# A perceiver layer on one core: a prologue split by chunks with a buffer per x tile, and VectorE and ScalarE work moved in the last drain and the feed-forward stage

**Profile.** How to read it: one execution, slowest core, us unless ns; L and a number is a source line. 1 busy time by engine, 2 the same in 40 slices (tenths; PEclk the granted TensorE clock), 3 DMA queues, 4 the chain that set the end, 5 groups by cost and what they waited for, 6 DMA issues and landing times.

```text
span 832.2 us, 18450 instructions
## 1 busy us (share of the span) xinstructions
PE 806.0 (97%) x7414; PEld 640.1 (77%) x7414; DVE 421.0 (51%) x920; ACT 319.3 (38%) x676; POOL 363.1 (44%) x268
## 2 busy tenths in 40 slices
PE   5979899999999999999999999999998999999998
PEld 4867677777777777777787787877876778888886
DVE  5633444444444444443855587477767763545151
ACT  3223333333333333333436425354263343525140
POOL 2330734443434343446645363634355584335420
PEclk9999999999999999999999999999999999999999
DMA  7203111111111111113220010201102122243301
GB/s 266 97 4 93 50 48 47 47 47 47 47 47 47 47 47 47 47 58 103 76 78 26 27 51 2 77 26 52 51 2 77 62 95 74 99 152 102 102 1 50
DMA packets 21917, 52.42 MB, mean 63 GB/s; under 512 B 3056, under 2 KB 9328, under 8 KB 21744
## 3 DMA queue, kind: packets, MB, share of 16 engines
q1 hardware_dynamic: 21872, 51.79, 19.0%
HBM read 49.61 MB, written 2.16 MB: 62 GB/s over the span
## 4 chain that ended last, share of the span: by engine, by line
PE 88%; DVE 5%; DMA 2%; ACT 1%; issue 1%; POOL 1%; SPq 1%; POOLq 0%; ACTq 0%; DVEq 0%
PE proj L133 22%; PE proj L135 20%; PE proj L134 20%; PE quad L133 4%; PE quad L135 4%; PE quad L134 4%; PE quad L1502 2%; PE quad L1453 2%; PE tr L1485 2%; PE quad L1485 2%; PE quad L1566 1%; PE quad L1576 1%; DMA mask_raw<-in_mask 1%; DMA res<-in_ctx_main 1%; PE tr L1530 1%
## 5 line engine op out<-in xcount | busy, mean ns | idle before, releaser
L503 POOL TENSOR_TENSOR unit_lo<-raw,unit_hi 128x1024 fp32r<-128x1024 f32 x50 | 124.1, 2492 | 111.7 <-ACT unit_hi L728 111.0
L133 PE MATMUL proj<-unit_hi 128*128 128x512 f32 x384 | 158.2, 412 | 5.4 <-DVE unit_lo L1261 3.1
L135 PE MATMUL proj<-unit_hi,unit_lo 128*128 128x512 f32 x384 | 151.5, 394 | 0.0
L134 PE MATMUL proj<-unit_lo,unit_hi 128*128 128x512 f32 x384 | 151.1, 393 | 0.0
L133 PE MATMUL proj<-xt_s_hi,unit_hi 128*128 128x512 f32 x256 | 101.5, 396 | 1.1 <-DVE pr_t L1229 1.1
L134 PE MATMUL proj<-xt_s_lo,unit_hi 128*128 128x512 f32 x256 | 99.8, 390 | 0.0
L135 PE MATMUL proj<-xt_s_hi,unit_lo 128*128 128x512 f32 x256 | 99.7, 389 | 0.0
L133 PEld LDWEIGHTS proj<-unit_hi 128*128 128x128 f32 x384 | 73.0, 190 | 32.6 <-issue 14.8
L135 PEld LDWEIGHTS proj<-unit_hi,unit_lo 128*128 128x128 f32 x384 | 72.8, 190 | 16.2
L134 PEld LDWEIGHTS proj<-unit_lo,unit_hi 128*128 128x128 f32 x384 | 73.2, 191 | 13.4
L690 ACT ACTIVATE probs<-probs,exp_bias 128x257 f32<-128x257 f32 x128 | 63.5, 500 | 30.8 <-DVE exp_bias L997 30.8
(11 more groups left out here) (193 smaller groups left out, 1508.9 us busy)
## 6 DMA issues: line engine op xcount, KB each, us to landing
raw<-in_units SPq DMA_DIRECT2D x50, 512.0 KB, 3.7
res<-in_ctx_main SPq DMA_DIRECT2D x16, 768.0 KB, 4.4
x_raw<-in_x SPq DMA_DIRECT2D x8, 256.0 KB, 5.3
v_last_now<-vlast_scratch SPq DMA_DIRECT2D x64, 32.0 KB, 1.8
res<-in_x SPq DMA_DIRECT2D x2, 1024.0 KB, 6.1
out<-res SPq DMA_DIRECT2D x8, 256.0 KB, 3.3
mask_raw<-in_mask SPq DMA_DIRECT2D x16, 64.2 KB, 4.0
raw<-in_wq SPq DMA_DIRECT2D x1, 1024.0 KB, 10.9
```

The source lines that it names most:

```text
L133: pe.matmul(out, left[0], right[0], start=first, stop=False)
L134: pe.matmul(out, left[0], right[1], start=False, stop=False)
L135: return pe.matmul(out, left[1], right[0], start=False, stop=last)
L503: pool.tensor_tensor(lo[:, at, :], unit_raw[v], hi[:, at, :].bitcast(F32), ALU.subtract).then_inc(unit_ready, 1)
```

**Starting point.**

| | before |
|---|---|
| median of 3 runs | 832.85 us (832.59 to 833.15) |
| the profiled execution | 834.04 us, span 832.2 us |
| PE busy | 806.0 us, 97% |
| DVE busy | 421.0 us, 51% |
| ACT busy | 319.3 us, 38% |
| POOL busy | 363.1 us, 44% |
| chain of waits that ended last | PE 88%, DVE 5%, DMA 2%, ACT 1% |

**Reference program.**

```
x = x + cross(layernorm(x), ctx)           # 16 heads of 32; q = xn Wq, k = ctx Wk, v = ctx Wv
                                           # softmax(q k^T / sqrt(32)) v, then Wo
x = x + attn(layernorm(x))                 # 32 x 32 scores in each sequence, then Wo and a bias
x = x + ffn(layernorm(x)):
    z = z + causal_attn(rmsnorm(z) n1)
    z = z + silu(r up^T) down^T * w        # r = rmsnorm(z) n2, up 512 -> 2048
                                           # w: sum of the two largest gate weights, normalized
```

**Modification.** Prologue: the first context pair is loaded and split in three chunks, each right behind the weight chunk that it is multiplied with. The four key outputs gather in four banks chunk by chunk, ahead of the last rows. Every x tile has a raw buffer, in which it is also normalized, and its load waits for nothing. The transposes of the last two x tiles go to other banks. The value products stand earlier and the order on ScalarE and VectorE follows.

Attention, all four: ScalarE copies the first group's attention output ahead of the third exponential, and VectorE makes its low part while that exponential runs. In the last one, ScalarE's weight split stands behind the exponential, and the rows of `layer_rows` are spread over the waits for exponentials.

Feed-forward, first half: the gate weight and the four `normed` rows of the second half move from the steps j = 1 to 5 to behind the eighth up product.

```diff
+        first_key_bank = [*proj, *out_bank]
+        xt_bank = [*tr, *tr, *tr, proj[0], score_bank[0]]
-                x_raw = [sb(f"x_raw{i}", [P, D], F32, first) for i in range(HT)]
-                x_hat = [sb(f"x_hat{i}", [P, D], F32, first) for i in range(2)]
+                x_raw = [sb(f"x_raw{i}", [P, D], F32, first) for i in range(TILES)]
+            x_hat = x_raw
...
# SyncE
                 sp.dma_start(wk_raw[:, c, :], wk[:, c, :]).then_inc(wk_in[c], 16)
-            load_pair(0, 0)
+                sp.dma_start(ctx_raw[0][:, c, :], ctx_main[0, :, c, :]).then_inc((ctx_in[0], *first_in)[c], 16)
...
-            sp.wait_ge(w_lo, 4)
+            sp.wait_ge(w_lo, 6)
             load_pair(0, 1)
-            for t in range(HT, TILES):
-                sp.wait_ge(x_hat_ready, t - HT + 1)
-                load_x(t)
...
# ScalarE, attention
                 for m in range(KC):
                     copy_keys(layer, s, m)
+                    if m >= 3:
+                        high_attend(layer, s, m - 3)
+                    if m >= 1:
+                        exp(first_n + m - 1)
                     if m == 3 and (layer, s) == (1, 1):
                         high_unit(10, (0,))
-                    if m >= 1:
-                        exp(first_n + m - 1)
-                    if m >= 3:
-                        high_attend(layer, s, m - 3)
...
# ScalarE, prologue
             for c in range(CC):
                 act.wait_ge(wk_in[c], 16)
                 act.activation(wk_s[0][:, c, :], wk_raw[:, c, :], ACT.Copy).then_inc(w_hi, 1)
-            act.wait_ge(ctx_in[0], 16)
-            act.activation(ctx_s[0][0][:], ctx_raw[0][:], ACT.Copy).then_inc(first_hi, 1)
+                act.wait_ge((ctx_in[0], *first_in)[c], 16)
+                act.activation(ctx_s[0][0][:, c, :], ctx_raw[0][:, c, :], ACT.Copy).then_inc(w_hi, 1)
...
# VectorE, attention
                 for m in range(KC - 1):
                     softmax(layer, s, m)
+                    if m == 2:
+                        low_attend(layer, s, 0)
+                    elif (layer, s) == (1, 1):
+                        layer_rows(1, m)
                     softmax_end(layer, s, m)
-                    if (layer, s) == (1, 1):
-                        layer_rows(1, m)
-                low_attend(layer, s, 0)
+                    if m < 2 and (layer, s) == (1, 1):
+                        layer_rows(1, m + 2)
...
# VectorE, prologue
             for c in range(CC):
-                dve.wait_ge(w_hi, c + 2)
+                dve.wait_ge(w_hi, 2 * c + 2)
                 dve.tensor_tensor(wk_s[1][:, c, :], wk_raw[:, c, :], wk_s[0][:, c, :].bitcast(F32), ALU.subtract
                                   ).then_inc(w_lo, 1)
-            dve.wait_ge(first_hi, 1)
-            dve.tensor_tensor(ctx_s[0][1][:], ctx_raw[0][:], ctx_s[0][0][:].bitcast(F32), ALU.subtract
-                              ).then_inc(ctx_ready, 1)
+                dve.wait_ge(w_hi, 2 * c + 3)
+                dve.tensor_tensor(ctx_s[0][1][:, c, :], ctx_raw[0][:, c, :], ctx_s[0][0][:, c, :].bitcast(F32),
+                                  ALU.subtract).then_inc(w_lo if c < CC - 1 else ctx_ready, 1)
...
# VectorE, last attention and feed-forward
-            layer_rows(1, 3)
             attention(1, 1)
...
-                        if j == 1 and s == 0:
-                            gate_weight(0)
-                        if j in (2, 3, 4, 5) and s == 0:
-                            normed(2, 1, j - 2)
...
                     if f == 0 and s == 0:
+                        gate_weight(0)
+                        for tile in range(HT):
+                            normed(2, 1, tile)
                         dve.wait_ge(weight_ready, 1)
...
# TensorE, prologue
             for c in range(CC):
-                pe.wait_ge(w_lo, c + 2)
+                pe.wait_ge(w_lo, 2 * c + 2)
+                if c < CC - 1:
+                    pe.wait_ge(w_lo, 2 * c + 3)
+                else:
+                    pe.wait_ge(ctx_ready, 1)
+                for j in range(4):
+                    last = product(pe, first_key_bank[j][:], [w[:, c, j * P:(j + 1) * P] for w in wk_s],
+                                   [s[:, c, :] for s in ctx_s[0]], c == 0, c == CC - 1)
+                    if c == CC - 1:
+                        last.then_inc(k_full[j % 2], 1)
+            for c in range(CC):
                 last = product(pe, score_bank[0][:], [s[:, c, :] for s in last_s], [w[:, c, :] for w in wk_s],
                                c == 0, c == CC - 1)
             last.then_inc(last_rows_full, 1)
-            for j in range(4):
-                keys(0, 0, j)
+            pe.wait_ge(w_lo, 7)
+            values(0, 0, 0)
+            values(0, 0, 1)
+            transpose_x(0)
+            transpose_x(1)
...
+            values(0, 0, 2)
             transpose_x(2)
             transpose_x(3)
-            values(0, 0, 1)
-            pe.wait_ge(w_lo, 6)
+            for c in range(CC):
+                last = product(pe, out_bank[0][:], [s[:, c, :] for s in last_s], [w[:, c, :] for w in wv_s],
+                               c == 0, c == CC - 1)
+            last.then_inc(last_v_full, 1)
+            pe.wait_ge(w_lo, 8)
+            queries(0, 0)
             pe.wait_ge(last_k_done, 1)
-            queries(0, 0)
             queries(0, 1)
...
             transpose_x(6)
             transpose_x(7)
-            values(0, 0, 2)
             values(0, 0, 3)
```

More of the change, by code:

```diff
@@ L259, in layer_program @@
         last_in, last_zero = sem("last_in"), sem("last_zero")
-        first_hi, last_rows_full, last_rows_copied = sem("first_hi"), sem("last_rows_full"), sem("last_rows_copied")
+        last_rows_full, last_rows_copied = sem("last_rows_full"), sem("last_rows_copied")
         last_k_full, last_v_full, last_k_done, last_v_done = (
@@ L265, in layer_program @@
         mask_in = [sem(f"mask_in{i}") for i in range(2)]
-        x_in = [sem(f"x_in{i}") for i in range(HT)]
+        x_in = [sem(f"x_in{i}") for i in range(TILES)]
+        first_in = [sem(f"first_in{i}") for i in range(1, CC)]
         ctx_ready, mask_ready, k_last_ready = sem("ctx_ready"), sem("mask_ready"), sem("k_last_ready")
@@ L380, in load_x @@
             def load_x(t):
-                sp.dma_start(x_raw[t % HT][:], x_tiles[t]).then_inc(x_in[t % HT], 16)
+                sp.dma_start(x_raw[t][:], x_tiles[t]).then_inc(x_in[t], 16)
             def load_last_values(t, par):
@@ L399, in _ @@
             sp.dma_start(wq_raw, wq).then_inc(w_in[1], 16)
+            for t in range(HT, TILES):
+                load_x(t)
             load_mask(0, 0)
             load_mask(0, 1)
-            sp.wait_ge(w_lo, 4)
+            sp.wait_ge(w_lo, 6)
             load_pair(0, 1)
-            for t in range(HT, TILES):
-                sp.wait_ge(x_hat_ready, t - HT + 1)
-                load_x(t)
-            sp.wait_ge(w_lo, 6)
+            sp.wait_ge(w_lo, 8)
             for v in range(2):
@@ L667, in _, with copy_k @@
         def _(act):
-            def copy_k(t, par, j):
+            def copy_k(t, par, j, at=None):
                 q = 2 * t + par
@@ L671, in copy_k @@
                 act.wait_ge(k_full[bank], 2 * q + j // 2 + 1)
-                act.activation(k_all[par][:, j, :, 0:MAIN],
-                               proj[bank][:].rearrange("p (b n) -> p b n", b=2), ACT.Copy).then_inc(k_done[bank], 1)
+                act.activation(k_all[par][:, j, :, 0:MAIN], (proj[bank][:] if at is None else at[:])
+                               .rearrange("p (b n) -> p b n", b=2), ACT.Copy).then_inc(k_done[bank], 1)
             def copy_v(t, par, j):
@@ L706, in high_xt @@
                 at = slice((t % HT) * P, (t % HT) * P + P)
-                act.activation(x_t[0][:, :, at], tr[t % 2][:].rearrange("p (c n) -> p c n", c=KC), ACT.Copy
+                act.activation(x_t[0][:, :, at], xt_bank[t][:].rearrange("p (c n) -> p c n", c=KC), ACT.Copy
                                ).then_inc(xt_hi, 1)
@@ L814, in _ @@
                 act.activation(wk_s[0][:, c, :], wk_raw[:, c, :], ACT.Copy).then_inc(w_hi, 1)
-            act.wait_ge(ctx_in[0], 16)
-            act.activation(ctx_s[0][0][:], ctx_raw[0][:], ACT.Copy).then_inc(first_hi, 1)
+                act.wait_ge((ctx_in[0], *first_in)[c], 16)
+                act.activation(ctx_s[0][0][:, c, :], ctx_raw[0][:, c, :], ACT.Copy).then_inc(w_hi, 1)
             high_w(0, wv_raw, wv_s[0])
-            copy_k(0, 0, 1)
+            copy_k(0, 0, 1, first_key_bank[1])
+            copy_k(0, 0, 3, first_key_bank[3])
             high_w(1, wq_raw, wq_s[0])
-            copy_k(0, 0, 3)
-            for t in range(HT):
-                high_xt(t)
+            copy_v(0, 0, 0)
+            high_xt(0)
+            high_xt(1)
             act.wait_ge(last_k_done, 1)
             last_key(0, 0)
-            copy_v(0, 0, 0)
+            high_xt(2)
+            high_xt(3)
+            act.wait_ge(last_v_full, 1)
```

(66 more changed lines are left out.)

**Estimate beforehand.** TensorE, busy in 97% of the span, was taken to bound the kernel, so only its idle and slowed time could return. 832.85 - 7.0 - 1.7 - 0.8 = 823.35, say 823.5 us, range 820.0 to 828.0.

**Outcome.** Run time went down by 1.5%.

The kernel takes 820.49 us after the change (819.22 to 820.65, 4 runs) against 832.98 us before (832.59 to 833.15, 4 runs). The ratio is 0.9849, with a 95% interval of 0.9837 to 0.9862: 12.5 us faster.

The account below looks back on a forecast made before the run.

Parts of the forecast that it names:

- the three places: The prologue (first 60 us), the drain of the last attention and the feed-forward start; gains of 7.0, 1.7 and 0.8 us.
- the prologue: First 60 us: chunked context pair and a buffer per x tile shorten TensorE's idle and slowed time, 7.0 us net.
- the feed-forward rows: Start of feed-forward: moving rows from between the first up products frees VectorE for the activation; 0.8 of 1.1 us waits.
- the drain: End of the last attention: pieces moved off the softmax chain remove the gate's wait and a little more, 1.7 us.
- the sum for the prologue: Prologue: 3.1 (key products) + 3.0 (x) + 1.7 (clock) + 1.2 (last values' copy) - 1.3 - 0.7 = 7.0 us.
- the fall of the clock near 50 us: Prologue: the wait on x lowers the granted clock to 0.86 and 0.80 over ten microseconds; removing it gains 1.7 us.
- The later first product: Prologue start: the first product needs two chunks split instead of one, so TensorE starts later, a cost of 1.3 us.
- The small new waits: Prologue: VectorE carries the same work in a shorter time, so new small waits cost 0.7 us.
- The 3.0 us wait on x: Prologue: transposes wait for normalized x because its tiles share buffers; a buffer per tile removes the 3.0 us.
- The moved pieces: Last drain: a 1.06 us weight split ahead of an exponential and a 0.68 us heads subtraction move into gaps.
- The gate's wait of 1.5 us: Last drain: the gate's wait behind the softmax chain should vanish, most of the drain's 1.7 us.
- The feared way to a slower end: Prologue: late chunks leave gaps, TensorE stays at its lower clock, VectorE hands over x late; 835 us; slower: 0.02.

**Why the prediction was right, and where it was wrong.**

The prediction was 823.5 us, in a range of 820.0 to 828.0. Measured were 820.49 us: inside the range, the gain a third larger than forecast (12.5 us against 9.35). The direction and the three places were right; all three sizes were off, two too small (the prologue by 3.1 us, the feed-forward rows by 0.9 us) and one too large (the drain, by 1.0 us). That the third offsets part of the other two is luck.

**The main cause is the prologue: 10.1 us of the 12.5.** With the prologue part alone the kernel took 822.94 us, against 833.04 us for the kernel before beside it. The forecast gave it 7.0 us. Two things carry it:

- *Chunks.* The key products no longer wait 3.1 us for one large piece to be split; with the piece made whole again in the new kernel, and the last rows' products first again, it took 826.05 us, 5.6 us more. What the order alone is worth was not measured.
- *Normalized x in time.* With the old waits on x put back in the new kernel it took 824.44 us, 3.9 us more.

**The step that failed is the sum for the prologue, 3.1 us short, and its largest missing term that a trace shows is the clock at the start.** The forecast took 1.7 us for the fall of the clock near 50 us, and that was right: it is gone. It had no term for the start. TensorE starts at 1.2 GHz, where a product step takes 0.43 us instead of 0.23. Before, it made 9 products of the last rows at that pace, stood idle for 3.1 us, and made some 9 to 10 more; full speed came at 17.9 us. After, it makes 12 and has full speed at 11.7 us. About 7 steps x 0.20 us = 1.4 us. It is an estimate from two executions: in all those traced, the new start made 9 to 13 slow steps and the one with a large piece 15 to 20, so the term is uncertain by about 1 us. The Trainium skill, "TensorE: Matmul & The Clock Gate", section "What's actually happening", says that the lower rate is the default and that activity releases it; the 0.43 and 0.23 us steps agree.

**The later first product was overpriced.** The forecast charged 1.3 us because two chunks must be split first; the start moved from 6.0 to 6.3 us, 0.3 us. The small new waits were put at 0.7 us and came to 1.0. So the listed terms now give 3.1 + 3.0 + 1.7 + 1.2 + 1.4 - 0.3 - 1.0 = 9.1 us of the 10.1 measured and of the 10.5 in the traces; the last 1.0 to 1.4 us are in no row of the waits and stay unassigned.

**The 3.0 us wait on x had another cause than the one named.** The forecast put it down to shared buffers. The buffers were not what held the normalization of tile 6: it began at 45.18 us without idle time behind the two subtractions that stand ahead of it in VectorE's list. In the kernel before, this normalization took 2.65 us instead of 0.55, because GpSimd was splitting the second context pair from 39.8 to 47.5 us, and VectorE's instruction ended only behind it. One line that keeps GpSimd's split back until x is normalized, in the kernel before with its buffers as they were, brought 829.39 us against 832.95, 3.6 us. A buffer per tile, with the new order on VectorE, reaches the same by another way: all normalizations end at 35.6 us, about when the split begins (35.4 us). The two remedies act on the same wait, so their gains should not add; they were not run together.

**The last drain: the forecast gave 1.7 us, and all that was changed in the attention brought 0.7 us** (822.94 us with the prologue alone, 822.20 us with everything but the feed-forward part). The two runs' ranges overlap; by the traces the attention gains 1.2 us. Of these, 0.6 us is a wait on VectorE in the third drain and only 0.3 us stands in the last one. The moved pieces did leave the softmax's way, and a wait of 1.0 us for the heads' low part went with them. The gate's wait of 1.5 us is also gone from the trace, but not by the mechanism of the forecast: TensorE comes late to it, because its clock is at 1.2 GHz just ahead. In two executions without that fall (the old waits on x put back; GpSimd's diagonal copies put first) the wait stands there with 1.5 us. The weight split now reaches GpSimd (2.88 us) just ahead of the diagonal copies: TensorE waits 1.8 us for them, and beside a second split the softmax's multiplication takes 2.10 us (1.65 us in the kernel before, beside a split too). With the diagonal copies put first on GpSimd the kernel took 818.59 us, 1.4 to 1.9 us less. With the 0.7 us that makes 2.1 to 2.6 us in the attention, where the forecast had 1.7: what it left out is GpSimd's list.

**The feed-forward rows: the forecast gave 0.8 us, they brought 1.7 us.** With them put back the kernel took 822.20 us. The waits listed, 1.1 us, are the part that the profile books to the activation; by the starts of the products the two gaps come to 0.9 and 0.7 us, and both are gone.

The feared way to a slower end, gaps between the chunks' products, did not come: in the trace after, TensorE waits for nothing from 6.3 to 23 us.

**What to carry to other kernels.**

When one engine bounds the span, look at what it does before its clock is granted: filling an early gap pays for the gap and again for the faster steps behind it. Before moving a piece into another engine's gap, follow what it releases, on GpSimd too: a long GpSimd instruction delays the work listed behind it, and here it also held VectorE's normalizations and a multiplication of two SBUF operands. Where a VectorE instruction shows several times its usual duration, look at GpSimd's timeline at that time before you blame buffers or waits.

**What the runs showed of the hardware.**

**A VectorE instruction can be held until the GpSimd instruction beside it has ended.** With the old waits on x in the new kernel, two normalizations of 128x512 ran beside two GpSimd instructions of 4.14 and 3.51 us that followed each other directly. They took 3.89 and 3.74 us and ended 0.3 and 0.35 us behind them, one each; with GpSimd idle two took 0.99 us. So at the seam of the two GpSimd instructions the one that had waited was done, and the next was held by the second. Other instructions kept their pace: in the kernel before, two subtractions that read PSUM took 1.29 us from 43.98 us on, while GpSimd split the second pair, and with the diagonal copies put first a reduction (`den`, SBUF to SBUF) took 0.67 us beside a GpSimd split. The Trainium skill, "SBUF — State Buffer", section "Who interferes with whom", says that some VectorE instructions share a port pair with GpSimd and that whoever issues first keeps the other out entirely. The trace agrees.

**A fall of the clock need not cost anything.** In the last drain the kernel after runs at 1.2 GHz for 3.4 us, behind a wait of 1.8 us. The new kernel with the old waits on x put back has the same 1.8 us wait and no fall there, and then waits 1.5 us for the operand of the gate's product, to the same end: it stands 4.4 us behind the kernel after on both sides of the drain. The slower steps only filled a wait that VectorE's chain would have made.

**The fall does not come with every such wait.** In the pair loop's second pass TensorE waits 2.0 to 2.6 us for GpSimd in every kernel. In the profiled executions of three of them (the one with only the prologue part of the change, the one with the first pair in one piece, and the kernel before with GpSimd's split kept back) the clock then fell for 3.4 us, which moved the rest by 1.4 to 2.0 us; in the others it did not. Differences of one to two microseconds between two single traces can be this, and the medians decide.
